# The order of token rows in two DRAM buffers of a mixture-of-experts kernel

### What is the reference?

```python
h = h_norm * gamma[:, None, :] + beta[:, None, :]
h_flat = h.reshape(-1, D)                                   # N = 2048, D = 256
probs = jax.nn.softmax(h_flat @ router_w, axis=-1)
gates, idx = jax.lax.top_k(probs, TOPK)                     # TOPK = 2 of E = 8
gates = gates / gates.sum(-1, keepdims=True)
combine = jnp.zeros((N, E)).at[jnp.arange(N)[:, None], idx].add(gates)
hid = jax.nn.relu(jnp.einsum('nd,edf->nef', h_flat, exp_w1) + exp_b1)   # FF = 1024
eout = jnp.einsum('nef,efd->ned', hid, exp_w2) + exp_b2
x = x + jnp.einsum('ned,ne->nd', eout, combine).reshape(x.shape)
# then, on the 8 images f = x:
df = -gradv_Af + gradvv_Bf * 0.5        # first and second differences of A*f and B*f
out = jnp.maximum(f + df * dt[:, None, None], 0.0)
```

### What does the change do?

Token 128 j + p is kept in row 16 p + j of both DRAM buffers (`h_rows` shifted by its spare row, `y_rows` once for each choice). The store, the two kinds of loads and the numbers that the one-hot matmul hands out follow that order. A partition's 16 tokens are then 16 rows side by side, and one j of neighbouring partitions is 16 rows apart. The tokens' order inside the expert tiles stays.

```diff
-        h_rows_tok = h_rows[1:1 + N, :].rearrange("(j p) d -> p j d", p=P)
-        y_rows_tok = y_rows.rearrange("(c j p) d -> c p j d", c=TOPK, p=P)
+        h_rows_tok = h_rows[1:1 + N, :].rearrange("(p j) d -> p j d", p=P)
+        y_rows_tok = y_rows.rearrange("(c p j) d -> c p j d", c=TOPK, p=P)
@@
             for c in range(TOPK):
                 sign = 1 - 2 * c
-                number(token_of[:, NJ * c:NJ * c + NJ], [[sign * P, NJ]], base=sign, by_partition=sign)
+                number(token_of[:, NJ * c:NJ * c + NJ], [[sign, NJ]], base=sign, by_partition=sign * NJ)
```

### Where does the old version spend its time?

The page is one execution under the profiler, slowest core; times in us unless marked ns, Lnnn a source line. Parts: engine busy times, 40 slices in busy tenths (PEclk is TensorE's granted clock), DMA queues, the critical chain, the costliest instruction groups (busy, mean ns, idle before and its releaser), DMA issues.

```text
span 356.3 us, 6562 instructions
## 1 busy us (share of the span) xinstructions
PE 304.0 (85%) x1963; PEld 264.1 (74%) x1963; DVE 285.2 (80%) x523; ACT 252.6 (71%) x465; POOL 160.7 (45%) x136
## 2 busy tenths in 40 slices
PE   1759133899999999999999999999999988467886
PEld 0648123899999999999999999999999978122334
DVE  4896773598899889988888988998898893299991
ACT  1688213796997899699699979969978870188421
POOL 2566306144345445543533554554354413287650
PEclk9999655899999999999999999999999999699999
DMA  7904355886677787766867886776784500596832
GB/s 270 379 7 127 110 225 168 312 265 218 213 256 264 269 278 254 263 198 244 281 205 261 266 294 208 247 242 224 229 266 152 158 3 30 171 300 118 179 103 77
DMA packets 49860, 74.27 MB, mean 208 GB/s; under 512 B 3349, under 2 KB 40751, under 8 KB 49712
## 3 DMA queue, kind: packets, MB, share of 16 engines
q1 hardware_dynamic: 45104, 62.29, 53.5%
q0 software_dynamic: 4368, 11.54, 10.6%
q10 hardware_dynamic: 368, 0.20, 0.2%
HBM read 63.51 MB, written 9.31 MB: 204 GB/s over the span
## 4 chain that ended last, share of the span: by engine, by line
PE 72%; DVE 13%; DMA 6%; ACT 3%; issue 3%; POOL 1%; SPq 1%; DVEq 0%; POOLq 0%; ACTq 0%
PE psum L1005 24%; PE psum L1032 19%; PE psum L1034 10%; PE psum L998 5%; PE psum L974 2%; PE psum L1000 2%; PE psum L1027 2%; DMA t_y<-y_rows 2%; PE psum L1069 1%; DMA x_sb<-t_y 1%; PE psum L913 1%; PE psum L924 1%; DMA x_sb<-in_x_dram 1%; PE psum L1068 1%; DVE t_d1b2f L1540 1%
## 5 line engine op out<-in xcount | busy, mean ns | idle before, releaser
L798 POOL DMA_INDIRECT gathered<-h_rows,src_cur x40 | 64.9, 1622 | 123.1 <-DVE src_cur L1336 103.3
L1032 PE MATMUL psum<-w_split,hid 128*128 128x512 f32 x296 | 106.7, 403 | 1.4 <-DVE y_sb L1388 1.4
L1005 PE MATMUL psum<-slot_h,w_split 128*128 128x256 f32 x768 | 97.4, 287 | 2.3 <-DVE slot_h L1353 1.5
L1005 PEld LDWEIGHTS psum<-slot_h,w_split 128*128 128x128 f32 x768 | 95.4, 195 | 3.5 <-issue 2.9
L1034 PE MATMUL psum<-w_split,hid 128*128 128x256 f32 x296 | 82.8, 280 | 0.0
L1347 DVE TENSOR_TENSOR w_split<-raw_b,w_split 128x2048 fp32r<-128x2048 f32 x23 | 52.7, 2292 | 19.6 <-ACT w_split L622 19.6
L1032 PEld LDWEIGHTS psum<-w_split,hid 128*128 128x128 f32 x296 | 55.6, 188 | 14.1 <-issue 1.7
L654 ACT ACTIVATE hid<-relu 128x512 fp32r<-128x512 f32 (+1 forms) x92 | 51.0, 590 | 16.4 <-DVE relu L1359 16.4
L811 POOL DMA_INDIRECT y_rows<-y_sb,dst_cur x39 | 48.7, 1249 | 28.6 <-issue 11.6
L645 ACT ACTIVATE relu<-psum,b_cur 128x256 f32<-128x256 f32 x128 | 53.6, 490 | 10.8 <-PE psum L1005 9.0
L1341 DVE TENSOR_TENSOR w_split<-raw_a,w_split 128x2048 fp32r<-128x2048 f32 x23 | 52.6, 2285 | 8.8 <-DMA gathered<-h_rows,src_cur 5.9
(11 more groups left out here) (184 smaller groups left out, 395.3 us busy)
## 6 DMA issues: line engine op xcount, KB each, us to landing
raw_a<-in_L_cond_exp_w_dram SPq DMA_DIRECT2D x23, 1024.0 KB, 6.2
raw_b<-in_L_cond_exp_w_dram SPq DMA_DIRECT2D x23, 1024.0 KB, 5.6
t_y<-y_rows SPq DMA_DIRECT2D x6, 512.0 KB, 8.4
x_sb<-in_x_dram SPq DMA_DIRECT2D x4, 512.0 KB, 6.7
h_rows<-h_tok SPq DMA_DIRECT2D x16, 128.0 KB, 2.2
x_sb<-t_y POOLq DMA_DIRECT2D x4, 512.0 KB, 4.8
out_dram<-t_out SPq DMA_DIRECT2D x3, 512.0 KB, 3.0
b_all<-in_L_cond_exp_b_dram SPq DMA_DIRECT2D x1, 1024.0 KB, 10.4
```

Of the source, the lines that this page charges most:

```text
L798: pool.indirect_dma_start(out=gathered[:, par, t, :], out_offset=None, in_=h_rows, in_offset=bass.IndirectOffsetOnAxis(ap=src_cur[:, par, ...
L1005: last = pe.matmul(banks[bank][:, ST * (blk % 2):ST * (blk % 2) + rows], w_split[:, 0, par, w, at:at + P], slot_h[:, par, h, k, 0:rows], s ...
L1032: pe.matmul(out.rearrange("p (w d) -> p w d", w=2), hid[:, par, 0, blk, P * t:P * t + P], w_split[:, 1, par, :, D * blk:D * blk + D], star ...
```

### What were the times without the change?

| | |
|---|---|
| time, median of 3 | 357.35 us (357.21 to 358.29) |
| span of the profiled execution | 356.3 us |
| busy share PE / DVE / ACT / POOL | 85% / 80% / 71% / 45% |
| DMA packets | 49860, 74.27 MB; 40751 under 2 KB |
| `h_rows<-h_tok`, 16 stores | 128 KB each, 2.2 us to landing |
| `t_y<-y_rows`, 6 loads | 512 KB each, 8.4 us to landing |
| end of the chain, by engine | PE 72%, DVE 13%, DMA 6%, ACT 3% |

### What was predicted before the run?

The prediction took the kernel to be bound, where the new layout is read back, by one transfer, the last of four first loads. It summed 357.35 - 1.2 = 356.1 us, range 354.3 to 357.8.

### Faster or slower?

New time over old: 1.0038, so close to no change.

The kernel became slower: 358.8 us (median of 8, 357.77 to 360.06) against 357.3 us (357.18 to 358.29), ratio 1.0038 with a 95% interval of 1.0025 to 1.0052. That is 1.5 us.

The account below looks back on a forecast made before the run.

Parts of the forecast that it names:

- That pieces of 2 and 4 KB run at 375 GB/s, so that the same 1.65 MB need 4.4 us.: Read-back of y_rows, until the last of four first loads lands: 5.3 us in place of 7.1, 1.8 us gained at most.
- Some of it goes to the following loads, whose pieces are now twice as large as the first ones' and which come sooner; I keep 1.2 us.: Same read-back: later loads take part of the gain of at most 1.8 us, leaving 1.2 us off the kernel's time.
- That the remaining loads end earlier too is worth nothing, as nothing on the chain waits for them.: Loads of y_rows after the four first ones: ending earlier was given no gain in the kernel's time.
- That strided stores, gathers and scatters are hidden.: Expert loop: the 16 KB stride is hidden, TensorE waiting 0.3 us for gathers; only first gather and last scatter on the path.
- The rival, about 361 us by badly served strided rows in the last scatter and the first gather.: Last scatter of 2.10 us takes twice as long, first gather likewise, loads gain nothing: about 361 us; chance of slower 0.14.

### Why was the prediction wrong?

The main cause of the 1.5 us is the order in which the rows of `y_rows` are read back. With the row order of these loads changed alone (their pieces of DRAM grow with it), and stores, gathers and scatters as before, the kernel took 359.34 us against 357.8 us, a ratio to the kernel before of 1.0036 where the whole change has 1.0038. The loss arises while the first pair's four loads overlap with the loads of the other pairs, and it falls on the last of the four. With the others held back until the four had landed, the kernel with the new order was the faster one, 360.17 us against 360.99 us; without that hold it is the slower one, 358.8 us against 357.3 us. In the traces, one execution of each, the last of the four lands 5.2 us after the first issue with the new order and 5.9 us with the old one when it is held apart from the others, and 7.9 and 7.1 us when they run together.

- **That pieces of 2 and 4 KB run at 375 GB/s, so that the same 1.65 MB need 4.4 us.** This is the step that failed: 7.1 us until the last first load has landed were to become 5.3, and became 7.9. The rate was taken from stretches in full flow, where it holds and more: the later loads reached 380 to 439 GB/s against 343 to 376. But the path ends before that flow begins. In the stretch that counts, 305 to 312.2 us, the kernel moved 230 GB/s against 229, since both kernels pass through a slump of 150 to 250 GB/s when first and later loads run together, and with the new order it lasts five slices of 0.55 us instead of three. Of the first pair's 512 pieces, 448 had landed after 3.4 us; the last came at 6.7 us. A load is complete with its last piece, so the mean rate said little. The Trainium skill (DMA: Bandwidth & Descriptors, "Why a DMA increments its semaphore by 16 and not by 1") says that up to 16 engines share a transfer and finish independently, and that the full count alone means that all data has landed. The trace agrees with the late few pieces, but does not name the engines that carried them.
- **"Some of it goes to the following loads, whose pieces are now twice as large as the first ones' and which come sooner; I keep 1.2 us."** The direction was right, the sizes wrong. The prediction put the gain at 1.8 us at most and left 0.6 us of it to the later loads. By the traces the new order gains 0.7 us alone (5.9 - 5.2), and the later loads cost the last first load 2.7 us with it against 1.2 us with the old order, 1.5 us more. The reason given, larger pieces that come sooner, was at most part of it. With all pieces at 1 KB in both orders, and the later loads issued no sooner, the new order still took 358.2 us against 357.41 us, with intervals that do not meet, so the places of the rows account for about 0.8 us. The remaining 0.7 us may come from the pieces' size or the sooner issue, which was not shown: cutting only the later loads to 2 or 1 KB gave ratios to the kernel before of 1.0016 and 1.0022, whose intervals overlap that of the change (1.0025 to 1.0052), so this share stays open. So does the reason why the new places, rows of neighbouring partitions 16 KB instead of 1 KB apart and a partition's own rows side by side instead of 128 KB apart, prolong the slump.
- **"That the remaining loads end earlier too is worth nothing, as nothing on the chain waits for them."** True of the trace, but there was little room. With the new order and the later loads held until the first four had landed, ScalarE waited 1.9 us for the second pair, and the kernel took 360.17 us. With the later loads held for the first load alone, it took 358.62 us against 357.41 us, and the chain ran through the second pair.
- **That strided stores, gathers and scatters are hidden.** Right. The last scatter took 2.10 us as before, the first gather 2.76 us against 2.77, GpSimd waited 103.3 us for VectorE's indices as before, and the new order of the loads alone gave all of the loss.
- **The rival, about 361 us by badly served strided rows in the last scatter and the first gather.** Its sign came true, its place did not: scatter and first gather cost nothing, the loads did. Nor were the strided rows slow when read alone, in pieces of 2 KB (5.2 us against 5.9); alone in pieces of 1 KB they were not tried.

### What carries over to other kernels?

A rate read from a long stretch in full flow says little about a few loads that end a chain some 7 us after their issue; for those, look at the throughput slice by slice and at when the last piece lands. When several loads are in flight and one of them is waited for, test it alone and together before a layout is changed for its sake, with old and new addresses. And holding back the others helps only as far as their own consumers have slack; here both holds that were tried used up more than that.

### What did the runs show of the hardware?

With all loads of `y_rows` in 1 KB pieces, placing the rows of neighbouring partitions 16 KB instead of 1 KB apart, and a partition's own rows side by side instead of 128 KB apart, cost 0.8 us of the kernel's time (358.2 us against 357.41), and the traces show a longer slump where first and later loads overlap: six slices of 0.55 us at or under 270 GB/s instead of four. With the first loads alone, the new places (in pieces of 2 KB) did no harm: 3.89 us for the last load against 4.46 us.

A slump of this kind came in all eight traces in which first and later loads overlapped, after the later loads were issued and whatever the pieces' size; its lowest slice was at 128 to 186 GB/s. Where the later loads were held until the first ones had landed they too began slowly (141, 246 and 194 GB/s in their first slices with the new order), with nothing else to share with. In the slump of the changed kernel a single piece of 4 KB took up to 1.4 us, against 159 ns in full flow.
